# A modulated transformer block on one core: ga applied behind the back projection, and filler products on TensorE

### What does this kernel compute?

```python
h = layernorm(x) * (1 + ca) + sa                  # x: 32 sequences x 256 tokens x 128 channels
z = rmsnorm(h) @ in_proj_w.T; z = short_conv(z)   # split into x2, x1, v
y = (long_conv(x1 * v) + x1 * v * D_skip) * x2
y = y @ out_proj_w.T + h                          # "y2" in the kernel
zm = rmsnorm(y, post_norm_w)
mlp = gelu(zm @ l1_w.T) * (zm @ l2_w.T) @ l3_w.T  # inner width 336
x = x + ga * (y + mlp)                            # ga: one row of 128 per sequence
h = layernorm(x) * (1 + cb) + sb
e = argmax(h @ gate_w.T)                          # one of 2 experts for each token
x = x + gb * (relu(h @ w1[e] + b1[e]) @ w2[e] + b2[e] + relu(h @ sw1 + sb1) @ sw2 + sb2)
```

### What was edited?

ga is no longer multiplied into the weights. The back projection uses `l3_sb` itself; TensorE adds y2 (the group's part of `res`) with the identity product instead of x; VectorE multiplies the bank by ga (`scaled_half`) and adds x in one operation over 512 columns. `xg` and `l3g` are gone. The negated mean and the two additions of epsilon move from VectorE and GpSimd to ScalarE; the score's product moves behind the MLP's. Before the mixer TensorE makes 10 identity products of 433 columns in float32 that nothing reads, one and two more after the first two output projections, and two more before the first expert tile, once all sorted rows are stored.

```diff
@@ SyncE
                 if 2 <= s <= NG:
-                    wait(sp, "gay_s", s - 2)
-                    wait(sp, "l3g_s", s - 2)
+                    wait(sp, "x1_s", s - 2)
                     load_ga(s - 1, (s - 1) % 2)
-                    wait(sp, "l3_mm", (s - 2) * SEQ)
                     load_xin(s - 1, (s - 1) % 2)
@@ ScalarE, between znorm and gelu(1)
+                if has(s, 3, loop):
+                    mean = mv[:, :].rearrange("p (j k) -> p j k", k=2)
...
+                    hold(act, "mean_s", s - 2)
+                    act.activation(negm[:, :], mean[:, :, 0], ACT.Copy, scale=-1.0).then_inc(S["negm_s"], 1)
+                    act.activation(rstd2, mean[:, :, 1], ACT.Identity, bias=ln_eps[:, :]).then_inc(S["veps2"], 1)
@@ ScalarE, after the squares of y2
+                    hold(act, "sumsq2", s + 1)
+                    act.activation(rms2, sumsq[:, :], ACT.Identity, scale=1.0 / P, bias=rms_eps[:, :]).then_inc(S["meps2"], 1)
@@ VectorE
-                def x1_half(b):
-                    x1 = row_part(rows[(q - 3) % 4], ROW, X1, X1 + P)
+                x1 = row_part(rows[(q - 3) % 4], ROW, X1, X1 + P)
+
+                def scaled_half(b):
                     js = slice(b * SQT, (b + 1) * SQT)
+                    ga = mod_tile(ga_rows[1 - q % 2], 0, 1, b)
                     dve.wait_ge(S["l3_mm"], (s - 3) * SEQ + b + 1)
                     dve.tensor_tensor(x1[:, js, :], L3B[b][:, :].rearrange("p (j c) -> p j c", c=P)[:, js, :],
-                                      xg[:, :].rearrange("p (j c) -> p j c", c=P)[:, js, :], ALU.add).then_inc(S["x1_s"], 1)
-                    dve.wait_ge(S["x1_s"], (s - 3) * SEQ + b + 1)
-                    for j in range(b * SQT, (b + 1) * SQT):
-                        i = dve.bn_stats(stats[:, 6 * j:6 * j + 6], x1[:, j, :])
-                    return i
+                                      ga.rearrange("p (o c) -> p o c", o=1).to_broadcast([P, SQT, P]), ALU.mult).then_inc(S["x1m_s"], 1)
...
-                    dve.wait_ge(S["mean_s"], s - 2)
-                    dve.tensor_tensor(negm[:, :], mv[:, :].rearrange("p (j k) -> p j k", k=2)[:, :, 0], minus[:, :], ALU.mult).then_inc(S["mvar2"], 1)
...
+                if has(s, 3, loop):
...
+                    dve.tensor_tensor(x1, x1, xin[1 - q % 2][:, :].rearrange("p (j c) -> p j c", c=P), ALU.add).then_inc(S["x1_s"], 1)
+                    hold(dve, "x1_s", s - 2)
+                    for j in range(TILES):
+                        i = dve.bn_stats(stats[:, 6 * j:6 * j + 6], x1[:, j, :])
+                    i.then_inc(S["bn2"], 1)
                 if has(s, 2, loop):
                     gated(0)
+                if has(s, 3, loop):
+                    hold(dve, "bn2", s - 2)
...
+                    for j in range(TILES):
+                        i = dve.bn_aggr(mv[:, 2 * j:2 * j + 2], stats[:, 6 * j:6 * j + 6])
+                    i.then_inc(S["mean_s"], 1)
...
-                    dve.tensor_tensor(tiles(xg[:, :]), tiles(group(s - 2)), per_sequence(ga_rows[q % 2], 0, 1), ALU.mult).then_inc(S["gay_s"], 1)
@@ GpSimd
-                    for b in range(SEQ):
-                        ga = mod_tile(ga_rows[q % 2], 0, 1, b)[0:FW, :]
-                        i = pool.tensor_tensor(l3g[:, b * FFC * P:(b + 1) * FFC * P].rearrange("p (n c) -> p n c", c=P),
-                                               l3_sb[:, :].rearrange("p (n c) -> p n c", c=P),
-                                               ga.rearrange("p (o c) -> p o c", o=1).to_broadcast([FW, FFC, P]), ALU.mult)
-                    i.then_inc(S["l3g_s"], 1)
...
-                    pool.tensor_scalar(rms2, sumsq[:, :], 1.0 / P, RMS_EPS, ALU.mult, ALU.add).then_inc(S["meps2"], 1)
...
-                    pool.tensor_scalar(rstd2, var, 1.0, LN_EPS, ALU.mult, ALU.add).then_inc(S["veps2"], 1)
@@ TensorE
+            def stay_busy(count):
+                spare_bank = bank[3]
+                width = min(cst.shape[1], spare_bank.shape[1])
+                for _ in range(count):
+                    pe.matmul(spare_bank[:, 0:width], ident, cst[:, 0:width], start=True, stop=True)
+
+            stay_busy(10)
...
-                                          l3g[:, (b * FFC + n) * P:(b * FFC + n + 1) * P], start=False, stop=n == FFC - 1,
+                                          l3_sb[:, n * P:(n + 1) * P], start=False, stop=n == FFC - 1,
...
-                        pe.matmul(L3B[b][:, here], ident, xin[q % 2][:, here], start=j == b * SQT, stop=False, skip_group_check=True)
+                        pe.matmul(L3B[b][:, here], ident, tok(s - 2, j), start=j == b * SQT, stop=False, skip_group_check=True)
...
                     i.then_inc(S["outp"], 1)
+                    if isinstance(s, int) and s < 2:
+                        stay_busy(s + 1)
@@ TensorE, before the first expert tile
+            for i in range(2):
+                pe.wait_ge(sorted_out[i], ALL * NG // 2)
+            stay_busy(2)
             input_rows(0, 0)
```

More of the change, by code:

```diff
@@ L127, in adaln_block @@
         dst = [sb(f"dst{i}", [P, TILES], U32) for i in range(2)]
-        minus = sb("minus", [P, TILES])
+        ln_eps, rms_eps = (sb(n, [P, 1]) for n in ("ln_eps", "rms_eps"))
         other, tile_at = (sb(n, [1, STEPS], I32) for n in ("other", "tile_at"))
@@ L173, in adaln_block @@
         mlp = sb("mlp", [FW, FFC * GT])
-        l3g = sb("l3g", [FW, SEQ * FFC * P])
-        yx, znorm, xg, cent, product = (sb(n, [P, GT]) for n in ("yx", "znorm", "xg", "cent", "product"))
+        yx, znorm, cent, product = (sb(n, [P, GT]) for n in ("yx", "znorm", "cent", "product"))
         zT = [sb(f"zT_{h}", [P, GT], F32R) for h in ("hi", "lo")]
@@ L218, in adaln_block @@
         xvT_s trx xv_s conv_mm y_act y_dve
-        yx_s outp y2_s sumsq2 meps2 roots_s rms2_s znorm_s trZ zT_hi zT_lo up_mm gelu_s mlp_s l3g_s gay_s l3_mm x1_s bn2 mean_s mvar2
+        yx_s outp y2_s sumsq2 meps2 roots_s rms2_s znorm_s trZ zT_hi zT_lo up_mm gelu_s mlp_s l3_mm x1m_s x1_s bn2 mean_s negm_s
         veps2 nmr_s xhat_s h2a_s h2_s prod_s score_s marks_s back_s pre_s pos_s base_s
@@ L628, in step @@
                     i.then_inc(S["znorm_s"], 1)
+                if has(s, 3, loop):
+                    mean = mv[:, :].rearrange("p (j k) -> p j k", k=2)
+                    if has(s, 4, loop):
+                        hold(act, "xhat_s", s - 3)
+                    hold(act, "mean_s", s - 2)
+                    act.activation(negm[:, :], mean[:, :, 0], ACT.Copy, scale=-1.0).then_inc(S["negm_s"], 1)
+                    act.activation(rstd2, mean[:, :, 1], ACT.Identity, bias=ln_eps[:, :]).then_inc(S["veps2"], 1)
                 if has(s, 2, loop):
@@ L771, in sorting_constants @@
                 dve.memset(ones[:, :], 1.0)
-                dve.memset(minus[:, :], -1.0)
+                dve.memset(ln_eps[:, :], LN_EPS)
+                dve.memset(rms_eps[:, :], RMS_EPS)
                 dve.memset(marks[:, :], 0.0)
@@ L881, in step @@
                         dve.wait_ge(sorted_out[1 - q % 2], loaded_all(s - 7, 1 - q % 2))
[L882 to L890, removed]
-                    dve.wait_ge(S["mean_s"], s - 2)
-                    dve.tensor_tensor(negm[:, :], mv[:, :].rearrange("p (j k) -> p j k", k=2)[:, :, 0], minus[:, :], ALU.mult).then_inc(S["mvar2"], 1)
+                    dve.wait_ge(ga_in[1 - q % 2], loaded(s - 3, 1 - q % 2, 16))
+                    scaled_half(0)
+                    scaled_half(1)
                 if has(s, 5, loop):
@@ L901, in step @@
                     dve.tensor_tensor(base[1 - other_q][:, :], bank[3][:, TILES:TILES + 1], base[other_q][:, :], ALU.add).then_inc(S["base_s"], 1)
+                if has(s, 3, loop):
+                    dve.wait_ge(xin_in[1 - q % 2], loaded(s - 3, 1 - q % 2, 16))
+                    dve.wait_ge(S["x1m_s"], (s - 2) * SEQ)
+                    dve.tensor_tensor(x1, x1, xin[1 - q % 2][:, :].rearrange("p (j c) -> p j c", c=P), ALU.add).then_inc(S["x1_s"], 1)
[3 more added lines that the diff above has]
+                    i.then_inc(S["bn2"], 1)
                 if has(s, 2, loop):
                     gated(0)
+                if has(s, 3, loop):
+                    hold(dve, "bn2", s - 2)
+                    if has(s, 4, loop):
+                        hold(dve, "veps2", s - 3)
+                    for j in range(TILES):
+                        i = dve.bn_aggr(mv[:, 2 * j:2 * j + 2], stats[:, 6 * j:6 * j + 6])
+                    i.then_inc(S["mean_s"], 1)
                 if has(s, 0, loop):
@@ L914, in step @@
                     dve.tensor_tensor(h2.rearrange("p (b q) c -> p b q c", b=SEQ), tiles(cent[:, :]), per_sequence(cs_rows[q % 2], 1, 2), ALU.add).then_inc(S["h2_s"], 1)
-                    dve.wait_ge(S["h2_s"], s - 3)
-                    wait(dve, "score_s", s - 4)
-                    dve.tensor_tensor(p3, h2, gate_row[:, :].rearrange("p (o c) -> p o c", o=1).to_broadcast([P, TILES, P]), ALU.mult).then_inc(S["prod_s"], 1)
```

(34 more changed lines are left out.)

### Where does the old version spend its time?

The page is one execution under the profiler, slowest core; times in us unless marked ns, Lnnn a source line. Parts: engine busy times, 40 slices in busy tenths (PEclk is TensorE's granted clock), DMA queues, the critical chain, the costliest instruction groups (busy, mean ns, idle before and its releaser), DMA issues. The chain is left out here.

```text
span 609.4 us, 11114 instructions
## 1 busy us (share of the span) xinstructions
PE 523.8 (86%) x2948; PEld 388.0 (64%) x2948; DVE 429.4 (70%) x1049; ACT 370.0 (61%) x898; POOL 292.5 (48%) x341
## 2 busy tenths in 40 slices
PE   6999999989569988988989750699999999999990
PEld 3544454446358877767767550578888888888870
DVE  4678888721237999999999883367777767777771
ACT  6477878853135465464465440488778877887760
POOL 6355544520033588888888876003432343244234
PEclk9999999998959999999999985699999999999996
DMA  6589776818662469677865533435554555455431
GB/s 201 163 277 260 248 224 212 253 49 267 221 199 77 129 199 296 193 198 195 189 187 135 175 114 129 156 122 174 184 197 138 180 190 182 138 197 192 147 121 34
DMA packets 92176, 108.80 MB, mean 179 GB/s; under 512 B 6272, under 2 KB 75280, under 8 KB 92144
## 3 DMA queue, kind: packets, MB, share of 16 engines
q1 hardware_dynamic: 81200, 84.52, 47.5%
q0 software_dynamic: 6272, 17.08, 7.7%
q10 hardware_dynamic: 4672, 6.82, 3.3%
HBM read 64.74 MB, written 25.76 MB: 149 GB/s over the span
## 5 line engine op out<-in xcount | busy, mean ns | idle before, releaser
L1100 POOL DMA_INDIRECT out<-o_rows,dst x68 | 72.1, 1060 | 153.2 <-DVE dst L984 137.0
L961 DVE TENSOR_TENSOR hid_lo<-hid,hid_hi 128x512 fp32r<-128x512 f32 x136 | 93.0, 691 | 58.3 <-ACT hid_hi L668 34.5
L1146 PE MATMUL bank<-hT,win_taps 128*128 128x512 f32 (+2 forms) x192 | 87.3, 591 | 0.0
L1091 POOL DMA_INDIRECT sorted_rows<-rows,pos x64 | 65.8, 1028 | 23.7 <-issue 23.1
L1146 PEld LDWEIGHTS bank<-hT,win_taps 128*128 128x128 f32 x192 | 35.2, 190 | 38.2 <-issue 35.5
L1210 PE MATMUL bank<-h2T_hi,pick_up 128*128 128x512 f32 x136 | 56.2, 413 | 0.0
L1312 PE MATMUL bank<-hid_hi,pick_down 128*128 128x512 f32 x136 | 53.6, 396 | 0.6 <-DVE hid_lo L961 0.6
L1227 PE MATMUL bank<-l3g,mlp 112*128 112x128 f32 x384 | 46.8, 278 | 6.7 <-DVE mlp L859 6.7
L1227 PEld LDWEIGHTS bank<-l3g,mlp 112*128 112x128 f32 x384 | 44.1, 192 | 9.3 <-issue 5.3
L619 ACT ACTIVATE mlp<-bank 112x512 f32<-112x512 f32 x48 | 26.8, 586 | 36.6 <-PE bank L1210 36.6
L627 ACT ACTIVATE znorm<-res,roots 128x128 f32 (+1 forms) x64 | 20.4, 390 | 46.5 <-POOL roots L1077 46.5
(11 more groups left out here) (172 smaller groups left out, 1337.1 us busy)
## 6 DMA issues: line engine op xcount, KB each, us to landing
rows<-sorted_rows SPq DMA_DIRECT2D x17, 514.0 KB, 3.8
pick_up<-w_both SPq DMA_DIRECT2D x17, 514.0 KB, 3.1
pick_down<-w_both SPq DMA_DIRECT2D x17, 514.0 KB, 3.0
toep_middle<-filter SPq DMA_DIRECT2D x8, 1024.0 KB, 7.4
toep_front<-filter SPq DMA_DIRECT2D x6, 1024.0 KB, 7.0
rows<-sorted_rows SPq DMA_DIRECT2D x17, 256.0 KB, 3.1
gate_rows<-stage ACTq DMA_DIRECT2D x16, 256.0 KB, 4.4
convolved<-stage SPq DMA_DIRECT2D x16, 256.0 KB, 3.6
```

The source lines that it names most:

```text
L961: dve.tensor_tensor(ring(hid_lo, k), ring(hid, k), ring(hid_hi, k).bitcast(F32), ALU.subtract).then_inc(S["hid_lo_s"], 1)
L1091: pool.indirect_dma_start(sorted_dram.ap(), bass.IndirectOffsetOnAxis(ap=pos[1 - q % 2][:, j:j + 1], axis=0), rows[place][:, j * ROW:(j + ...
L1100: pool.indirect_dma_start(out, bass.IndirectOffsetOnAxis(ap=dst[parity][:, j:j + 1], axis=0), o_rows[parity][:, j * P:(j + 1) * P], None). ...
L1146: i = pe.matmul(by_sequence(dst[:, :])[:, :, lag:], win_taps[:, at:at + P], by_sequence(h[:, :])[:, :, 0:length - lag], start=lag == 0, st ...
```

### How fast was the old version?

| what | value |
|---|---|
| time, median of 3 (lowest to highest) | 610.76 us (609.31 to 611.86) |
| the profiled execution: its time, its span | 611.22 us, 609.4 us |
| busy over the span: PE, DVE, ACT, POOL | 523.8, 429.4, 370.0, 292.5 us |
| busy in 235 to 245 us: PE, DVE, ACT, POOL | 8.43, 9.30, 6.03, 8.23 us of 10 |
| granted TensorE clock, 168 to 180 us (start of the mixer) | 0.50 |
| the same, 370 to 390 us (end of the mixer, first expert tile) | 0.50 |
| the same, 184 to 216 us and 392 to 400 us | 1.00 |
| first rows from sorted order: transfer issued, transposed from | 381.07 us, 384.17 us |

### What was expected?

VectorE was taken to set the mixer's pace, GpSimd's chain close behind, with TensorE's own work as the next limit. 610.8 - 14 (steps) - 2 (fillers at the mixer's start) - 0.5 (before the experts) = 594 us, range 586 to 603.

### Faster or slower?

Change in run time: -2.9%.

The changed kernel takes 592.65 us (median of 4, 591.68 to 594.85) against 610.69 us before: ratio 0.971, 95% interval 0.9676 to 0.9745. It is faster by about 18 us. The profiled executions span 589.8 and 609.4 us.

A forecast was written before the change was run, and what follows sets the result against it.

The forecast's parts named there:

- VectorE sets the pace: Mixer steps: VectorE sets the 11.4 us step, GpSimd's chain to znorm close behind; about 1.4 us of VectorE's time go.
- The 1.26 us seem held by the products: VectorE's negated mean, 4 columns, mixer step: its 1.26 us seem held by GpSimd's two l3g products, 1.0 us each.
- ScalarE takes three short operations: Mixer steps: ScalarE, idle half the time, takes three short operations; no cost is counted for them in the sum.
- The step falls to 10.1 or 10.3 us, where TensorE's own work stops it: Mixer steps: from 11.4 us to 10.1 or 10.3 us, bounded by TensorE's work; 12 steps times 1.2 us is 14 us.
- The fillers: Mixer's start: up to 4.5 us back, up to 2 lost, 2 us net; before the experts 0.5 us.

### Why was the prediction right, and where its reasons were wrong?

The prediction was 594 us: 14 us from a shorter step of the mixer, because VectorE would have less to do and GpSimd would be done earlier, and 2.5 us from the filler products. The kernel took 592.65 us. By the two profiles, 11.8 us come from the twelve steps and 2.3 us from the fillers. That the total came within 1.4 us is partly luck: of the 19.6 us between the profiles' spans, 3.3 us more lie in the first 20 us, where the change edits nothing, and about 2 us in smaller differences around the steps that nobody forecast. The main cause is not the one the prediction put first.

**The main cause.** In the kernel before, GpSimd's instruction stream was full in every step, and the change takes its two ga products (2.0 us a step) out of it. With the two products alone left out of the kernel before, it took 593.9 us and a step 10.53 us, as much as the whole change gives (10.52 us; before, 11.45). With the negated mean on ScalarE and both products in place a step took 11.80 us, and with one of the two products left out of that kernel it took 10.24 us. The stream is to be read start to start, not by busy time. GpSimd's timeline of the kernel before, one step (`l3g` marks the two products; the two operations of `roots` by `half` are the reciprocal roots of the two norms, and znorm needs the first; `sorted_rows` marks the row stores):

```profile
301.36 1.98 POOL L1068 TENSOR_TENSOR l3g<-l_sb,ga_rows 112x384 f32<-112x384 f32 x2
303.43 0.19 POOL L1075 TENSOR_SCALAR roots<-sumsq 128x4 f32<-128x4 f32 x1
303.70 1.04 POOL L1077 TENSOR_TENSOR roots<-roots,half 128x4 f32<-128x4 f32 x1
304.82 0.59 POOL L1081 TENSOR_SCALAR roots<-mv 128x4 f32<-128x4 f32 x1
305.50 1.45 POOL L1083 TENSOR_TENSOR roots<-roots,half 128x4 f32<-128x4 f32 x1
307.03 0.20 POOL L1085 TENSOR_TENSOR nmr<-negm,roots 128x4 f32<-128x4 f32 x1
307.90 1.06 POOL L1091 DMA_INDIRECT sorted_rows<-rows,pos  x1 [0.68 <-issue]
309.27 0.96 POOL L1091 DMA_INDIRECT sorted_rows<-rows,pos  x1 [0.30 <-issue]
310.54 0.96 POOL L1091 DMA_INDIRECT sorted_rows<-rows,pos  x1 [0.30 <-issue]
311.81 0.96 POOL L1091 DMA_INDIRECT sorted_rows<-rows,pos  x1 [0.30 <-issue]
```

No bracket names another engine: the gaps that have one are its own issue time. It issues its last row store at 311.8 us and then begins the next step's products, 11.4 us after the last ones. Its busy share (8.23 of 10 us from 235 to 245 us) hid that, for the four row stores cost 1.27 us each start to start and count as 0.96. VectorE with 9.30 us of 10 looked fuller, and was not the limit. The steps themselves point the same way: the two before the row stores began, at 215.6 us, took 9.9 and 10.0 us, and those from then on 11.4.

The products are not all of the limit. Of their 2.0 us only 0.92 us were gained with them alone left out, because VectorE's stream is full at 10.5 us: it then had no wait for another engine, and GpSimd stood idle 1.1 us a step before an operation that needs VectorE's negated mean. So VectorE sets the step in that kernel.

**"VectorE sets the pace": wrong for the kernel before.** The prediction took the length of VectorE's stream, and the 1.26 us of its negated mean in it, for what set the step. This is the step that failed. With the negated mean moved to ScalarE alone, VectorE had 1.26 us less to do in each step, and the kernel took 613.7 us against 612.2 (ratio 1.005): VectorE now waited 12.4 us in nine steps for ScalarE's gelu, for which it had not waited before.

**"The 1.26 us seem held by the products": right.** With the products left out the negated mean took 0.164 us. In the kernel before it ends at 303.37 us, and GpSimd's products end at 303.34:

```profile
302.04 1.33 DVE L892 TENSOR_TENSOR negm<-mv,minus 128x4 f32<-128x4 f32 x1
```

The Trainium skill, page "SBUF — State Buffer", section "Who interferes with whom", says that a VectorE instruction with two SBUF inputs contends with a GpSimd instruction that reads SBUF, and that the order of issue decides which of the two is blocked. The trace agrees: the negated mean reads two tiles in SBUF and came second. The gated product and the addition to `res` behind it, which take one input from PSUM, took 0.67 us each, though the second ran beside GpSimd's first root (303.70 to 304.74 us).

**"ScalarE takes three short operations" at no cost: wrong, but hidden.** The epsilon additions take 0.28 and 0.30 us, and ScalarE has the room (busy 72 us of 115). But the one that GpSimd's second root needs stands behind znorm, which waits for GpSimd's first root, so GpSimd waits 1.8 us a step for ScalarE in the middle of its own stream (19.4 us in 11 steps). With the products put back into the changed kernel, the step grew to 12.99 us, 1.5 us above the kernel before, and the kernel took 628.8 us. With the epsilon additions left on GpSimd, the negated mean on ScalarE and one product of two left out, the step was 10.24 us, below the changed kernel's. That the moved additions are the whole of this cost was not tried by a run that moves them alone.

**"The step falls to 10.1 or 10.3 us, where TensorE's own work stops it": too low, and most likely another engine stops it.** The step is 10.5 us, so the twelve steps gave 11.8 us and not 14; GpSimd's stream with that wait for ScalarE fills it. From the traces: its first root starts at 290.44, 301.12 and 311.80 us, 10.68 us apart, and the only waits between are for the epsilon addition and for its own issue. That this wait is now the limit was not tried by a run of its own.

**The fillers: right in sum by the traces, wrong in parts.** I took 2 us at the mixer's start (4.5 us given back, up to 2 lost) and 0.5 us before the experts. With all of them left out of the changed kernel, the traces show 0.9 us at the mixer's start and 1.4 us from the last steps to the end; the medians differ by more, 598.1 us against 592.65. The ten ran from 158.80 to 166.31 us, 7.5 us, and VectorE's input for the first projection was ready at 165.6: the projection started at 166.14, 0.55 us behind its input, where without fillers it is 0.15 us behind. So they held it by about 0.4 us, not 2. They gave back less than 4.5 us too: TensorE waited 1.1 us for znorm and then 1.5 us for VectorE, and from 175.2 us on its products ran at 1.2 GHz again for about 3 us (granted clock 0.57 from 175 to 179 us, 1.00 just before). Before the experts two fillers were enough: the first expert products then ran at 2.4 GHz from 368.24 us on, where without them they ran at 1.2 GHz until 373.4.

### What carries over to other kernels?

Read an in-order engine's stream start to start over one step and look for a bracket that names another engine. If there is none, that engine may be full, whatever its busy share says. The reading finds suspects, and a run decides: here it held for GpSimd, at 8.23 us of 10, and for VectorE too, at 9.30, whose stream hid a wait of 1.1 us as a long operation. So compare an operation's length with what its kind takes elsewhere before it counts as work. Taking 1.26 us from VectorE gained nothing, taking one product of 1.0 us from GpSimd gained 1.56 us a step.

An operation moved off a full engine can cost more than it saves if its result comes back by a way that waits for that same engine's earlier output. Judge the parts of a change one by one: here one edit by itself gave as much in the steps as the whole, the fillers gave 2 us by the traces, and the rest cost time unseen.

### What did the runs show of the hardware that was not expected?

- A VectorE operation of 4 columns took 1.26 us beside GpSimd's products and 0.16 us without them. It goes the other way too: in the changed kernel GpSimd's nmr (4 columns, 0.20 us before) takes 1.25 us on average (one from 294.40 to 295.62 us, while VectorE's product of two SBUF tiles ran from 294.88 to 295.56; why nmr was held, though its record begins first, stays open). With GpSimd's products moved behind the root, the stall went to another VectorE operation with two SBUF inputs (1.37 us on average for 0.68).
- Issuing one indirect row store costs GpSimd mostly 1.27 us start to start, of which 0.96 us count as busy; the four take 4.9 us of a step of 11.4, from the first one's start to the next step's products. With the products left out, single ones took up to 1.50 us busy.
- The 3.3 us that the two profiles, before and changed, differ by ahead of the mixer come from the first 20 us. TensorE's eight products of the first modulation rows start at 8.1 us in both, and take 3.78 us in the one and 1.99 us in the other; the 32 products behind them take 8.86 and 7.17 us. The granted clock is 1.00 in the records of both. Of the eight profiles here, five show the slow start and three the quick one. The three are those of the kernels without `l3g`; whether that is chance, and what makes the start slow, stays open. Since the timed executions of one kernel spread by 3 to 8 us, part of the measured 18 us may be this and not the mixer.
